# Fold's second half rounded later, the first group's layer-1 blocks in three banks, and two transposes and a residue placed elsewhere

## The chip, the cores and the metric

The kernel runs on one core of one Trainium2 chip. The metric is device time in microseconds (us) of one launch, the median of several. Five engines work side by side, each through its own list of instructions in order, and meet only at semaphores: TensorE (matmuls; the trace shows its weight loads apart, as PEld), VectorE (DVE), ScalarE (ACT), GpSimd (POOL, which here issues the gathers) and SyncE (SP, which issues the other transfers).

## The reference

A small recommender scores 2048 rows. Each row has a user, looked up in a table of 125000 rows, four small fields (hour, gender, age, attribute), and 256 visual numbers.

```python
face = scale[:, None, :] * jnp.tanh(face)            # gender, attribute, age
embeddings = jnp.concatenate([user[:, None, :], hr[:, None, :], face], axis=1)
...
fm = linear_part + second_order[:, None]
vis = visual @ visu_w.T + visu_b                     # 256 -> 64
x = jnp.concatenate([embeddings.reshape(B, 5 * FACE_K), vis], axis=1)
x = jax.nn.relu(x @ w1.T + b1)                       # 384 -> 512
x = jax.nn.relu(x @ w2.T + b2)                       # 512 -> 512
x = x @ w3.T + b3                                    # 512 -> 2
return jax.nn.softmax(fm + x, axis=1)
```

## The kernel before

The 2048 rows go through in 8 groups of 256, each of two tiles of 128. Products of fp32 accuracy are made of reduced fp32r matmuls: every operand is split into a rounded part (`_hi`, made by ScalarE) and the residue (`_lo`, made by VectorE from the original and the rounded part), and three matmuls, hi x hi, lo x hi and hi x lo, are added in PSUM.

The fold: layer 1's weights for the four small fields are multiplied once with the tables themselves (L837), in two halves of 256 columns, one in `ps_fm` and one in `ps_l2[2]`; `fold_half_hi` and `fold_half_lo` round them. From then on these fields enter layer 1 as a product of `fold_hi`/`fold_lo` with `hot_scaled`, a matrix with the scale where a row's code matches.

For every group, in this order:
- `visual_hi`, `visual_lo` split the visual numbers, and `project` (L715) brings them to 64; its two halves of partitions are summed by `projection_rest` (ScalarE, `vis_rest`) and `sum_projection` (VectorE, in `xa_bank(g)`).
- `transpose_users` (L724) puts the gathered user rows beside it; it waits for the gather and for `vis_rest`. `inputs_hi`, `inputs_lo` split the two as `xa_hi`, `xa_lo`.
- `layer1` is four blocks of 128 hidden units, m = 0 to 3: two table matmuls (L732, L733), two of `xa_hi` (L739, L740) and one of `xa_lo` (L743) each, 256 columns wide. Blocks 0 and 1 share the PSUM bank `ps_h[0]`, blocks 2 and 3 share `ps_h[1]`. `hidden_hi` and `hidden_lo` round a bank at a time, 512 columns.
- `layer2` is twelve 512-wide matmuls for each tile (L778, L780, L781); it starts in banks seeded by ScalarE (`seed`) except for the first two tiles, and `output_dots` on VectorE multiplies the result with the two rows of w3.
- `lookups`, `fm_scale` and `fm_take` make the factorisation part.

The groups are overlapped by hand: each engine's list is written out, and in the loop over g from 1 the layer 2 of group g stands beside the layer 1 of group g+1 and the projection of group g+2. The first group is special. Its layer 1 is made while weights still arrive; its layer 2 is `first_layer2`, first all eight matmul pairs with `w2_hi`, k by k for both tiles, then the eight matmuls with `w2_lo` (L802), while ScalarE and VectorE split w2 chunk by chunk (`w2_split`, `w2_rest`). `keep_warm` issues dummy matmuls on zeros.

## Time and profile before

| what | us |
|---|---|
| median of 3 runs | 92.11 (92.01 to 92.55) |
| profiled execution, its own time | 91.95 |
| its span in the trace | 89.5 |
| TensorE busy | 82.3 |
| VectorE busy | 66.3 |
| ScalarE busy | 48.5 |

The span is the time from the first to the last instruction in the trace; the execution's own time has some 2.5 us around it. Busy times overlap, since engines work side by side. A TensorE row's duration holds the matmul's way through the array, so rows overlap, and the distance between two starts is what a matmul costs in a stream.

### The profile page before, as it was taken

Reading aid. Unit: us, or ns where it says so; the run is one execution under the profiler, and the core shown is the slowest. Engines: PE = TensorE matmul, PEld = TensorE weight load, DVE = VectorE, ACT = ScalarE, POOL = GpSimd, SP = SyncE. Lnnn points to the kernel's source line nnn. Section 1 sums busy time; section 2 is a strip of 40 time slices with the busy share of each in tenths; the row PEclk is TensorE's granted clock in tenths of the full one; section 3 lists DMA queues with packets and bytes.
Section 4 is the critical chain, followed back from the end, with each engine's and each line's share of the span. In section 5 each row is a group of like instructions: output and inputs, shape, how many; then the busy total and the mean of one; then the engine's idle time right before and its main releaser. Section 6 shows DMA issues by size and latency. Waiting matters only on the chain.

```text
span 89.5 us, 1445 instructions
## 1 busy us (share of the span) xinstructions
PE 82.3 (92%) x472; PEld 68.1 (76%) x473; DVE 66.3 (74%) x180; ACT 48.5 (54%) x149; POOL 38.6 (43%) x45
## 2 busy tenths in 40 slices
PE   4969998999899899999999999999999999999920
PEld 1345667789889787898789888987898889878910
DVE  1715867999899997498549954994499969088981
ACT  1617449966793975466447644763577150980210
POOL 3575002787787787778778710000009602021110
PEclk9999999999999999999999999999999999999999
DMA  0999999999999998510000000000000000000000
GB/s 7 274 294 206 341 198 332 399 363 304 269 201 136 40 35 24 16 12 1 1 1 1 1 1 0 0 0 0 7 0 0 0 0 0 0 0 7 0 0 7
DMA packets 5288, 7.78 MB, mean 87 GB/s; under 512 B 1621, under 2 KB 2081, under 8 KB 5282
## 3 DMA queue, kind: packets, MB, share of 16 engines
q1 hardware_dynamic: 4256, 7.15, 23.4%
q0 software_dynamic: 1024, 0.54, 17.3%
q8 instruction: 4, 0.07, 0.3%
q14 instruction: 2, 0.02, 0.1%
q10 hardware_dynamic: 2, 0.00, 0.0%
HBM read 7.68 MB, written 0.02 MB: 86 GB/s over the span
## 4 chain that ended last, share of the span: by engine, by line
PE 76%; DVE 11%; DMA 4%; ACT 3%; issue 1%; SPq 1%; ACTq 0%; DVEq 0%
PE ps_l L778 13%; PE ps_l L780 13%; PE ps_l L781 13%; DMA fold_w_sb<-fold_w 4%; PE ps_h L732 4%; PE ps_h L733 4%; PE ps_h L739 4%; PE ps_h L743 3%; PE ps_h L740 3%; PE ps_xa L715 3%; DVE dot_sink L560 3%; PE ps_l L793 2%; PE ps_l L795 2%; PE ps_l L802 2%; PE ps_xa L724 2%; DVE h_lo L542 2%
## 5 line engine op out<-in xcount | busy, mean ns | idle before, releaser
L560 DVE SCALAR_TENSOR_TENSOR dot_sink<-ps_l,out_b 128x512 f32<-128x512 f32 x26 | 16.9, 688 | 9.8 <-PE ps_l L781 9.7
L288 POOL DMA_INDIRECT user_rows<-user_emb,emb_idx x16 | 16.6, 1036 | 13.3 <-DMA w_raw<-w 7.0
L778 PE MATMUL ps_l<-w_hi,h_hi 128*128 128x512 f32 x52 | 21.1, 405 | 0.0
L780 PE MATMUL ps_l<-w_lo,h_hi 128*128 128x512 f32 x52 | 20.5, 395 | 0.0
L781 PE MATMUL ps_l<-w_hi,h_lo 128*128 128x512 f32 x52 | 20.5, 395 | 0.0
L300 POOL DMA_INDIRECT fm_rows<-fm_user,fm_idx x16 | 15.7, 984 | 4.9 <-issue 4.9
L399 ACT ACTIVATE ps_l<-out_b 128x512 f32<-128x512 f32 x15 | 8.9, 596 | 6.5 <-DVE dot_sink L560 6.4
L781 PEld LDWEIGHTS ps_l<-w_hi,h_lo 128*128 128x128 f32 x52 | 9.8, 188 | 2.4
L542 DVE SCALAR_TENSOR_TENSOR h_lo<-ps_h,h_hi 128x512 fp32r<-128x512 f32 x16 | 10.4, 679 | 1.1 <-ACT h_hi L390 1.1
L778 PEld LDWEIGHTS ps_l<-w_hi,h_hi 128*128 128x128 f32 x52 | 9.8, 188 | 1.8
L780 PEld LDWEIGHTS ps_l<-w_lo,h_hi 128*128 128x128 f32 x52 | 9.8, 188 | 1.8
L390 ACT ACTIVATE h_hi<-ps_h 128x512 fp32r<-128x512 f32 x16 | 9.2, 591 | 3.4 <-PE ps_h L743 3.4
L732 PE MATMUL ps_h<-hot_scaled,fold_hi 128*128 128x256 f32 x32 | 9.2, 293 | 0.0
L739 PE MATMUL ps_h<-xa_hi,w_hi 128*128 128x256 f32 x32 | 9.0, 285 | 0.2 <-ACT xa_hi L358 0.2
L733 PE MATMUL ps_h<-hot_scaled,fold_lo 76*128 76x256 f32 x32 | 8.9, 283 | 0.0
L740 PE MATMUL ps_h<-xa_hi,w_lo 128*128 128x256 f32 x32 | 8.9, 280 | 0.0
L358 ACT ACTIVATE xa_hi<-ps_xa,visw_in 128x256 fp32r<-128x256 f32 x7 | 3.3, 473 | 10.2 <-PE ps_xa L724 8.1
L743 PE MATMUL ps_h<-xa_lo,w_hi 128*128 128x256 f32 x32 | 8.6, 280 | 0.0
L308 POOL TENSOR_TENSOR fm_total<-fm_sum,user_rows 128x768 f32<-128x768 f32 x1 | 1.9, 1923 | 15.2 <-DVE fm_sum L549 15.2
L739 PEld LDWEIGHTS ps_h<-xa_hi,w_hi 128*128 128x128 f32 x32 | 6.1, 190 | 0.7 <-issue 0.7
L732 PEld LDWEIGHTS ps_h<-hot_scaled,fold_hi 128*128 128x128 f32 x32 | 6.0, 189 | 0.5 <-DVE hot_scaled L514 0.5
L740 PEld LDWEIGHTS ps_h<-xa_hi,w_lo 128*128 128x128 f32 x32 | 6.1, 190 | 0.0
(121 smaller groups left out, 165.1 us busy)
## 6 DMA issues: line engine op xcount, KB each, us to landing
vis_in<-visual SPq DMA_DIRECT2D x8, 256.0 KB, 7.0
lookup_in<-lookup_inputs SPq DMA_DIRECT2D x8, 256.0 KB, 8.0
w_raw<-w SPq DMA_DIRECT2D x4, 256.0 KB, 7.5
out_b<-out_rows SPq DMA_DIRECT2D x1, 768.0 KB, 8.1
fold_w_sb<-fold_w SPq DMA_DIRECT2D x1, 512.0 KB, 3.8
user_rows<-user_emb,emb_idx POOLq DMA_INDIRECT x16, 8.2
w_raw<-hidden_w SPq DMA_DIRECT2D x1, 256.0 KB, 5.9
fm_rows<-fm_user,fm_idx POOLq DMA_INDIRECT x16
```

Of the source, the lines that this page charges most:

```text
L288: nc.gpsimd.indirect_dma_start(out=user_rows[:, t, :], out_offset=None, in_=user_emb, in_offset=bass.IndirectOffsetOnAxis(ap=emb_idx[:, t: ...
L300: nc.gpsimd.indirect_dma_start(out=fm_rows[:, t, :], out_offset=None, in_=fm_user, in_offset=bass.IndirectOffsetOnAxis(ap=fm_idx[:, t:t + ...
L542: nc.vector.scalar_tensor_tensor(out=r(h_lo[:, parity, 2 * j:2 * j + 2, :]), in0=ps_h[j][:], scalar=0.0, in1=h_hi[:, parity, 2 * j:2 * j + ...
L560: last = nc.vector.scalar_tensor_tensor(out=dot_sink[:, tile % 4, j, :], in0=rows, scalar=0.0, in1=w3_b[:, j, :], op0=ALU.max, op1=ALU.mul ...
L732: nc.tensor.matmul(o, r(fold_hi[:, mc]), r(hot_scaled[:, parity, :]), start=start, stop=False)
L733: nc.tensor.matmul(o, r(fold_lo[0:ROWS_A, mc]), r(hot_scaled[0:ROWS_A, parity, :]), start=False, stop=False)
L739: nc.tensor.matmul(o, r(w1_hi[:, mc]), r(xa_hi[:, parity, :]), start=False, stop=False)
L740: nc.tensor.matmul(o, r(w1_lo[:, mc]), r(xa_hi[:, parity, :]), start=False, stop=False)
L743: last = nc.tensor.matmul(ps_h[m // 2][:, m % 2, :], r(w1_hi[:, m * P:(m + 1) * P]), r(xa_lo[:, parity, :]), start=False, stop=stop)
L778: nc.tensor.matmul(o, hi, r(w2_hi[:, k, :]), start=(k == 0 and tile < ADDED_TILES), stop=False, skip_group_check=True)
L780: nc.tensor.matmul(o, hi, r(w2_lo[:, k, :]), start=False, stop=False, skip_group_check=True)
L781: last = nc.tensor.matmul(o, r(h_lo[:, parity, k, tc]), r(w2_hi[:, k, :]), start=False, stop=(k == KT - 1), skip_group_check=True)
```

## The change

- On ScalarE and VectorE the fold's second half is rounded after the first group's visual numbers and scales, where it was rounded ahead of them. Three of six dummy matmuls behind the fold are gone.
- The first group's layer-1 blocks lie in three banks: block 0 in `ps_h[0]`, block 1 in `ps_h[1]`, blocks 2 and 3 in `ps_fm`. They are rounded in three parts, `first_hi` and `first_lo`: block 0 alone, block 1 alone, 2 and 3 together, each with its count on a semaphore. The projection of group 1 goes to `ps_xa`, since `ps_fm` is taken. The dummy matmul in front of the first layer 2 is gone.
- The transposes of group 1 follow the first pair of `w2_lo` matmuls; `projection_rest(1)` and `sum_projection(1)` follow the splitting of w2.
- The transposes of group 2 follow the first three matmuls of layer 2 of group 1.
- In the pass g = 1 of VectorE's loop, `visual_lo(3)` is ahead of the output dots.

```diff
         def xa_bank(g):
-            return ps_fm if g == 1 else ps_xa
+            return ps_xa
+        def first_bank(m):
+            return ps_h[m][:, 0, :] if m < 2 else ps_fm[:, (m - 2) * GROUP:(m - 1) * GROUP]
+        def first_part(n):
+            return (ps_h[n][:, 0, :], slice(n, n + 1)) if n < 2 else (ps_fm[:], slice(2, 4))
...
+            def first_hi(n):
+                bank, ks = first_part(n)
+                act.wait_ge(first_ready, n + 1)
+                nc.scalar.activation(r(h_hi[:, 0, ks, :]).rearrange("p k r -> p (k r)"), bank,
+                                     ACT.Relu).then_inc(first_hi_done, 1)
...
             fold_half_hi(0)
-            fold_half_hi(1)
             visual_hi(0, 0)
             round_scale(0, 0)
+            fold_half_hi(1)
             projection_rest(0)
...
             visual_hi(1, 1)
-            hidden_hi(0, 0, 0)
+            first_hi(0)
             w2_split(0)
-            hidden_hi(0, 0, 1)
+            first_hi(1)
             w2_split(1)
-            projection_rest(1)
+            first_hi(2)
             w2_split(2)
             w2_split(3)
+            projection_rest(1)
...
             fold_half_lo(0)
-            fold_half_lo(1)
             visual_lo(0, 0)
             merge_scale(0, 0)
             scaled_hot(0, 0)
+            fold_half_lo(1)
             sum_projection(0)
...
             visual_lo(1, 1)
-            hidden_lo(0, 0, 0)
+            first_lo(0)
+            first_lo(1)
             w2_rest(0)
-            hidden_lo(0, 0, 1)
+            first_lo(2)
             w2_rest(1)
-            sum_projection(1)
             w2_rest(2)
             w2_rest(3)
+            sum_projection(1)
...
-            keep_warm(6, ps_l2[0][:])
+            keep_warm(3, ps_l2[0][:])
...
+            pe.wait_ge(xa_lo_done, 1)
+            for m in range(KT):
+                if m >= 2:
...
+                last = nc.tensor.matmul(first_bank(m), r(w1_hi[:, m * P:(m + 1) * P]), r(xa_lo[:, 0, :]),
+                                        start=False, stop=(m != 2))
+                if m != 2:
+                    last.then_inc(first_ready, 1)
             project(1, 1)
-            keep_warm(1, ps_l2[0][:])
             first_layer2()
```

Three places in the engines' lists show what moves.

TensorE, the first group's layer 1 behind its tables, before (`xa_hi` and `xa_lo` are the group's inputs, `ps_h0` and `ps_h1` the two banks):

```order
L739 MATMUL ps_h0<-xa_hi,w1_hi 128x256 [waits xa_hi_done,w1_lo_done]
L740 MATMUL ps_h0<-xa_hi,w1_lo 128x256
L739 MATMUL ps_h0<-xa_hi,w1_hi 128x256
L740 MATMUL ps_h0<-xa_hi,w1_lo 128x256
L743 MATMUL ps_h0<-xa_lo,w1_hi 128x256 [waits xa_lo_done]
L743 MATMUL ps_h0<-xa_lo,w1_hi 128x256
L739 MATMUL ps_h1<-xa_hi,w1_hi 128x256
L740 MATMUL ps_h1<-xa_hi,w1_lo 128x256
L739 MATMUL ps_h1<-xa_hi,w1_hi 128x256
L740 MATMUL ps_h1<-xa_hi,w1_lo 128x256
L743 MATMUL ps_h1<-xa_lo,w1_hi 128x256 [waits xa_lo_done]
L743 MATMUL ps_h1<-xa_lo,w1_hi 128x256
```

The same place in the change:

```order
L887 MATMUL ps_h0<-xa_hi,w1_hi 128x256 [waits xa_hi_done,w1_lo_done]
L889 MATMUL ps_h0<-xa_hi,w1_lo 128x256
L887 MATMUL ps_h1<-xa_hi,w1_hi 128x256
L889 MATMUL ps_h1<-xa_hi,w1_lo 128x256
L898 MATMUL ps_h0<-xa_lo,w1_hi 128x256 [waits xa_lo_done]
L898 MATMUL ps_h1<-xa_lo,w1_hi 128x256
L894 MATMUL ps_fm<-xa_hi,w1_hi 128x256
L896 MATMUL ps_fm<-xa_hi,w1_lo 128x256
L898 MATMUL ps_fm<-xa_lo,w1_hi 128x256
L894 MATMUL ps_fm<-xa_hi,w1_hi 128x256
L896 MATMUL ps_fm<-xa_hi,w1_lo 128x256
L898 MATMUL ps_fm<-xa_lo,w1_hi 128x256
```

Block 1 went from `ps_h0` to `ps_h1`, blocks 2 and 3 to `ps_fm`, and the two `xa_lo` matmuls of blocks 0 and 1 now end different banks.

TensorE, in the first layer 2, around the transposes of group 1 (the rows with `ident,user_rows`), before:

```order
L795 MATMUL ps_l2_0<-w2_hi,h_lo 128x512
L793 MATMUL ps_l2_1<-w2_hi,h_hi 128x512
L795 MATMUL ps_l2_1<-w2_hi,h_lo 128x512
L724 MATMUL ps_fm<-ident,user_rows 64x128 [waits vis_rest_done,user_in1]
L724 MATMUL ps_fm<-ident,user_rows 64x128
L793 MATMUL ps_l2_0<-w2_hi,h_hi 128x512 [waits w2_hi_done2,h_lo_done]
```

And in the change:

```order
L824 MATMUL ps_l2_1<-w2_hi,h_lo 128x512
L829 MATMUL ps_l2_0<-w2_lo,h_hi 128x512 [waits w2_lo_done0]
L829 MATMUL ps_l2_1<-w2_lo,h_hi 128x512
L752 MATMUL ps_xa<-ident,user_rows 64x128 [waits vis_rest_done,user_in1]
L752 MATMUL ps_xa<-ident,user_rows 64x128
L829 MATMUL ps_l2_0<-w2_lo,h_hi 128x512 [waits w2_lo_done1]
```

The transposes moved from the middle of the `w2_hi` matmuls to behind the first two `w2_lo` matmuls, and from `ps_fm` to `ps_xa`.

VectorE, the pass g = 1 of the loop, from `xa_lo` of group 2 on, before (`hidden2`, `dot_sink` are the output dots of tiles 1 and 2):

```order
L536 SCALAR_TENSOR_TENSOR xa_lo<-ps_xa,visw_in,xa_hi 128x256 [waits xa_hi_done]
L557 TENSOR_TENSOR hidden2<-ps_l2_1,out_b 128x512 [waits l2_ready]
L560 SCALAR_TENSOR_TENSOR dot_sink,mlp<-hidden2,out_b 128x512 [waits dve_step]
L560 SCALAR_TENSOR_TENSOR dot_sink,mlp<-hidden2,out_b 128x512
L560 SCALAR_TENSOR_TENSOR dot_sink,mlp<-ps_l2_2,out_b 128x512 [waits l2_ready]
L560 SCALAR_TENSOR_TENSOR dot_sink,mlp<-ps_l2_2,out_b 128x512
L525 TENSOR_TENSOR vis_lo<-vis_in,vis_hi 128x512 [waits vis_hi_done]
L549 TENSOR_TENSOR fm_sum<-ps_fm,face_scaled 128x128 [waits fm_face_done]
```

And in the change:

```order
L554 SCALAR_TENSOR_TENSOR xa_lo<-ps_xa,visw_in,xa_hi 128x256 [waits xa_hi_done]
L543 TENSOR_TENSOR vis_lo<-vis_in,vis_hi 128x512 [waits vis_hi_done]
L582 TENSOR_TENSOR hidden2<-ps_l2_1,out_b 128x512 [waits l2_ready]
L585 SCALAR_TENSOR_TENSOR dot_sink,mlp<-hidden2,out_b 128x512 [waits dve_step]
L585 SCALAR_TENSOR_TENSOR dot_sink,mlp<-hidden2,out_b 128x512
L585 SCALAR_TENSOR_TENSOR dot_sink,mlp<-ps_l2_2,out_b 128x512 [waits l2_ready]
L585 SCALAR_TENSOR_TENSOR dot_sink,mlp<-ps_l2_2,out_b 128x512
L574 TENSOR_TENSOR fm_sum<-ps_fm,face_scaled 128x128 [waits fm_face_done]
```

`vis_lo` of group 3 went from behind the dots to ahead of `hidden2`.

## Rows read from the trace of the kernel before

**Rows 1.** Stretches: us; busy us PE, PEld, DVE, ACT, POOL; clock; DMA share; GB/s.
```profile
14.77:20.69 5.92, 5.92 (x27) 4.76 (x27) 5.83 (x13) 5.05 (x15) 4.37 (x4) 1.00 1.04 373
...
31.30:85.60 54.30, 54.19 (x320) 46.93 (x318) 40.93 (x114) 28.26 (x97) 21.22 (x24) 1.00 0.13 4
```

**Rows 2.** TensorE's matmuls in order of time: start us, us, engine, line, operation.
```profile
13.87 0.39 PE L715 MATMUL ps_fm<-vis_hi,visw_both 128*128 128x256 f32 x2
14.10 0.39 PE L715 MATMUL ps_fm<-vis_lo,visw_both 128*128 128x256 f32 x2
14.77 0.50 PE L793 MATMUL ps_l<-w_hi,h_hi 128*128 128x512 f32 x1 [0.28 <-DVE h_lo L542]
...
20.69 0.28 PE L732 MATMUL ps_h<-hot_scaled,fold_hi 128*128 128x256 f32 x1
...
23.82 0.27 PE L765 MATMUL ps_fm<-tab_lo,hot 76*128 76x132 f32 x1
24.41 0.38 PE L724 MATMUL ps_xa<-ident,user_rows 128*64 128x128 f32 x2 [0.31 <-ACT vis_rest L352]
...
30.25 0.39 PE L715 MATMUL ps_xa<-vis_hi,visw_both 128*128 128x256 f32 x2
30.98 0.51 PE L715 MATMUL ps_xa<-vis_lo,visw_both 128*128 128x256 f32 x2 [0.33 <-DVE vis_lo L525]
31.32 0.39 PE L778 MATMUL ps_l<-w_hi,h_hi 128*128 128x512 f32 x1
```

**Rows 3.** VectorE in order of time, same columns.
```profile
14.63 0.68 DVE L573 TENSOR_TENSOR w_lo<-w_raw,w_hi 128x512 fp32r<-128x512 f32 x1
...
19.66 0.48 DVE L536 SCALAR_TENSOR_TENSOR xa_lo<-ps_fm,visw_in,xa_hi 128x256 fp32r<-128x256 f32 x1
...
20.66 0.29 DVE L616 TENSOR_TENSOR tab_lo<-tab,tab_hi 76x132 fp32r<-76x132 f32 x1
...
22.81 0.69 DVE L542 SCALAR_TENSOR_TENSOR h_lo<-ps_h,h_hi 128x512 fp32r<-128x512 f32 x1
23.90 0.69 DVE L542 SCALAR_TENSOR_TENSOR h_lo<-ps_h,h_hi 128x512 fp32r<-128x512 f32 x1 [0.41 <-ACT h_hi L390]
...
30.23 0.69 DVE L525 TENSOR_TENSOR vis_lo<-vis_in,vis_hi 128x512 fp32r<-128x512 f32 x1
```

**Rows 4.** ScalarE in order of time, same columns.
```profile
6.75 0.38 ACT L404 ACTIVATE fold_hi<-ps_fm 128x256 fp32r<-128x256 f32 x1 [0.69 <-PE ps_fm L837]
...
7.90 0.62 ACT L345 ACTIVATE vis_hi<-vis_in 128x512 fp32r<-128x512 f32 x1
...
11.81 0.47 ACT L358 ACTIVATE xa_hi<-ps_xa,visw_in 128x256 fp32r<-128x256 f32 x1 [0.94 <-PE ps_xa L724]
12.18 0.62 ACT L345 ACTIVATE vis_hi<-vis_in 128x512 fp32r<-128x512 f32 x1
13.39 0.60 ACT L390 ACTIVATE h_hi<-ps_h 128x512 fp32r<-128x512 f32 x1 [0.58 <-PE ps_h L743]
13.88 0.62 ACT L408 ACTIVATE w_hi<-w_raw 128x512 fp32r<-128x512 f32 x1
...
18.61 0.63 ACT L345 ACTIVATE vis_hi<-vis_in 128x512 fp32r<-128x512 f32 x1 [0.76 <-DMA vis_in<-visual]
...
20.04 0.31 ACT L447 ACTIVATE tab_hi<-tab 76x132 fp32r<-76x132 f32 x1
```

**Rows 5.** In order of time: the second gather's issue, and TensorE's weight loads.
```profile
4.71 0.94 POOL L288 DMA_INDIRECT user_rows<-user_emb,emb_idx  x1 [0.30 <-issue]
...
11.04 0.19 PEld L733 LDWEIGHTS ps_h<-hot_scaled,fold_lo 76*128 76x128 f32 x1
11.36 0.14 PEld L724 LDWEIGHTS ps_xa<-ident,user_rows 128*64 128x64 f32 x2
```

**Rows 6.** DMA issues from 4.6 to 4.8 us: queue, count, us to landing.
```profile
user_rows<-user_emb,emb_idx POOLq DMA_INDIRECT x1, 6.6
```

**Rows 7.** TensorE's matmuls in order of time, the fold's.
```profile
5.62 1.10 PE L837 MATMUL ps_fm<-fold_w_sb,early 128*128 128x256 f32 x4 [0.69 <-DMA fold_w_sb<-fold_w]
```

More of the change, by code:

```diff
@@ L201, in rec_program @@
         h_ready = sem("h_ready")
+        first_ready = sem("first_ready")
+        first_hi_done = sem("first_hi_done")
+        first_lo_done = sem("first_lo_done")
         h_hi_done = sem("h_hi_done")
@@ L388, in hidden_hi @@
             def hidden_hi(g, parity, j):
-                act.wait_ge(h_ready, g * 2 + j + 1)
+                act.wait_ge(h_ready, (g - 1) * 2 + j + 1)
                 nc.scalar.activation(r(h_hi[:, parity, 2 * j:2 * j + 2, :]), ps_h[j][:],
                                      ACT.Relu).then_inc(h_hi_done, 1)
+            def first_hi(n):
[3 more added lines that the diff above has]
+                                     ACT.Relu).then_inc(first_hi_done, 1)
             def seed(tile):
@@ L540, in hidden_lo @@
             def hidden_lo(g, parity, j):
-                dve.wait_ge(h_hi_done, g * 2 + j + 1)
+                dve.wait_ge(h_hi_done, (g - 1) * 2 + j + 1)
                 nc.vector.scalar_tensor_tensor(out=r(h_lo[:, parity, 2 * j:2 * j + 2, :]), in0=ps_h[j][:],
@@ L544, in hidden_lo, with first_lo @@
                                                op0=ALU.max, op1=ALU.subtract).then_inc(h_lo_done, 1)
+            def first_lo(n):
+                bank, ks = first_part(n)
+                dve.wait_ge(first_hi_done, n + 1)
+                nc.vector.scalar_tensor_tensor(out=r(h_lo[:, 0, ks, :]).rearrange("p k r -> p (k r)"), in0=bank,
+                                               scalar=0.0, in1=h_hi[:, 0, ks, :].rearrange("p k r -> p (k r)"),
+                                               op0=ALU.max, op1=ALU.subtract).then_inc(first_lo_done, 1)
             def fm_take(g, parity):
@@ L630, in _ @@
                 if g == 1:
+                    visual_lo(3, 1)
                     output_dots(1)
                 output_dots(2 * g)
-                visual_lo(g + 2, parity)
+                if g > 1:
+                    visual_lo(g + 2, parity)
                 fm_take(g, parity)
@@ L766, in lookups, with layer2 @@
                 last.then_inc(fm_ready, 1)
-            def layer2(g, parity, t):
+            def layer2(g, parity, t, users=None):
                 tile = 2 * g + t
@@ L775, in layer2 @@
                     if t == 0 and k % 2 == 0:
-                        pe.wait_ge(h_lo_done, g * 2 + k // 2 + 1)
+                        pe.wait_ge(h_lo_done, (g - 1) * 2 + k // 2 + 1)
                     hi = r(h_hi[:, parity, k, tc])
@@ L782, in layer2 @@
                                             stop=(k == KT - 1), skip_group_check=True)
+                    if k == 0 and users is not None:
+                        transpose_users(users)
                 last.then_inc(l2_ready, 1)
@@ L787, in first_layer2 @@
                 for k in range(KT):
-                    if k % 2 == 0:
-                        pe.wait_ge(h_lo_done, k // 2 + 1)
+                    pe.wait_ge(first_lo_done, min(k, 2) + 1)
                     pe.wait_ge(w2_hi_done[k], 1)
@@ L805, in first_layer2 @@
                             last.then_inc(l2_ready, 1)
+                    if k == 0:
+                        transpose_users(1)
             def last_layer2(half):
@@ L849, in _ @@
                 pe.wait_ge(fold_lo_done, m // 2 + 1)
-                layer1_tables(m, 0, start=(m % 2 == 0))
+                nc.tensor.matmul(first_bank(m), r(fold_hi[:, m * P:(m + 1) * P]), r(hot_scaled[:, 0, :]),
+                                 start=(m < 3), stop=False)
+                nc.tensor.matmul(first_bank(m), r(fold_lo[0:ROWS_A, m * P:(m + 1) * P]),
+                                 r(hot_scaled[0:ROWS_A, 0, :]), start=False, stop=False)
             pe.wait_ge(ident_in, 16)
@@ L855, in _ @@
             pe.wait_ge(xa_hi_done, 1)
-            for j in range(2):
-                for m in (2 * j, 2 * j + 1):
-                    layer1_hi(m, 0)
-                pe.wait_ge(xa_lo_done, 1)
-                for m in (2 * j, 2 * j + 1):
-                    layer1_lo(m, 0, stop=(m % 2 == 1))
+            for m in range(2):
+                nc.tensor.matmul(first_bank(m), r(w1_hi[:, m * P:(m + 1) * P]), r(xa_hi[:, 0, :]), start=False,
+                                 stop=False)
+                nc.tensor.matmul(first_bank(m), r(w1_lo[:, m * P:(m + 1) * P]), r(xa_hi[:, 0, :]), start=False,
+                                 stop=False)
+            pe.wait_ge(xa_lo_done, 1)
+            for m in range(KT):
+                if m >= 2:
+                    nc.tensor.matmul(first_bank(m), r(w1_hi[:, m * P:(m + 1) * P]), r(xa_hi[:, 0, :]), start=False,
+                                     stop=False)
+                    nc.tensor.matmul(first_bank(m), r(w1_lo[:, m * P:(m + 1) * P]), r(xa_hi[:, 0, :]), start=False,
+                                     stop=False)
+                last = nc.tensor.matmul(first_bank(m), r(w1_hi[:, m * P:(m + 1) * P]), r(xa_lo[:, 0, :]),
+                                        start=False, stop=(m != 2))
+                if m != 2:
+                    last.then_inc(first_ready, 1)
             project(1, 1)
-            keep_warm(1, ps_l2[0][:])
             first_layer2()
@@ L869, in _ @@
             lookups(0, 0)
-            transpose_users(2)
             for g in range(1, GROUPS - 2):
                 parity = g % 2
-                layer2(g, parity, 0)
+                layer2(g, parity, 0, users=(2 if g == 1 else None))
                 lookups(g, parity)
```

2 lines of the change are left out of this document (removed).

## The prediction

> **What bounds the kernel now.** I read the busy time by stretches first [rows 1]: from 31.30 to 85.60 us TensorE is busy 54.19 of 54.30 us, so that part is a fixed block of matmuls. The end behind it hangs on its last matmul. A change in front of 31.30 is therefore worth what it moves the first matmul of that block, the layer-2 row at 31.32 us [rows 2]. In the stretch from 14.77 to 20.69 VectorE, too, is busy 5.83 of 5.92 us [rows 1]; it has no spare time there to hide anything in.
>
> Then I read TensorE's rows in time [rows 2] and looked for starts that lie further apart than the work between them. From the middle of the first group on there are three such places:
> - Before the first layer 2. The last projection pair starts at 14.10, pairs start 0.23 apart (13.87, 14.10), so TensorE could go on at 14.33. It runs one dummy matmul and waits for `h_lo` until 14.77: 0.44 us.
> - Before the transposes of group 2. The last lookup starts at 23.82; half a pair's 0.23 later, at 23.93, the next matmul was possible; the transposes start at 24.41, behind `vis_rest`: 0.48 us.
> - In the projection of group 3. Its first pair starts at 30.25, so layer 2 could follow 0.47 later at 30.72; the second pair waits until 30.98 for `vis_lo` and layer 2 starts at 31.32: 0.60 us. VectorE is late there because `vis_lo` of group 3 stands behind four output dots [rows 3] (its last row, 30.23).
>
> Together 0.44 + 0.48 + 0.60 = 1.52 us. The change touches all three.
>
> **Part one: the fold's second half rounded later.** ScalarE rounds the second half between `fold_hi` and `vis_hi`. Without it in front, `vis_hi` of group 0 can start when the first `fold_hi` ends, 6.75 + 0.38 = 7.13 instead of 7.90 [rows 4]: up to 0.77 us earlier, and behind it the residue, projection and hot rows. Three dummies taken away keep TensorE's queue from delaying that. But the step after it, the transposes of group 0, needs the gathered user rows. The second gather is issued at 4.71 [rows 5] and lands 6.6 us later [rows 6], at 11.31; the transposes' first weight load starts at 11.36, 0.32 after the load before it, where half a pair's 0.23 would do [rows 5]. So they wait for the gather already, and the change does not move the gather: its queue, POOL's, has the same rows. I cost part one at nothing: what is gained in front becomes idle time of some 0.8 us ahead of 11.36. The cover is the gather; without it the part is worth up to 0.77 us. A loss I see only through the clock (below).
>
> **Part two: three banks, and the first two blocks alone.** Layer 1's matmuls are the same twelve, so TensorE's free time stays 14.33, now without the dummy. Block 0 ends one matmul earlier than two blocks did: `h_hi` starts at 13.39 - 0.12 = 13.27. At 128x256 I take 0.38 for it, the `fold_hi` row's [rows 4], and for the residue 0.48, the 128x256 `xa_lo` row's [rows 3]; both read PSUM at that size. With two hand-offs of 0.03, `h_lo` of block 0 is ready at 14.19, and layer 2 starts at 14.33: the 0.44 is won. If the narrow operations cost what the wide ones do, 0.60 and 0.69, it is ready at 14.62 and 0.15 is won. Block 1 stands on ScalarE behind a 128x512 weight rounding of 0.49 (pitch as from 13.39 to 13.88): `h_hi` at about 14.05, `h_lo` done near 14.95, and its layer-2 block starts at 14.33 + 0.94 = 15.27. It is in time.
>
> VectorE gets one operation more. Block 1's residue starts at about 14.45, takes some 0.40 of the engine, and the first w2 residue follows at 14.85 where it stood at 14.63. The list from there to `xa_lo` of group 1 has the same operations, only reordered: 19.66 - 14.63 = 5.03 [rows 3]. So `xa_lo` starts at 19.88 and ends at 20.36. TensorE would be free at 14.33 + 5.92 = 20.25 (14.77 to 20.69 in [rows 2]) and starts layer 1 of group 1 at 20.40: a new wait of 0.15, and 0.29 kept of 0.44.
>
> **Part three: group 1's transposes placed later.** They stood after eight layer-2 matmuls, and now follow eighteen (two of them of `w2_lo`). A matmul is 5.92 / 25 = 0.237 (24 of them, and the two short transposes counted as one), so they come at 14.33 + 18 x 0.237 = 18.60. `xa_hi` follows 0.45 after the transposes' load (11.36 to 11.81): 19.05, when before `vis_hi` of the next group, a later row of the queue, had already run from 18.61. Behind it in ScalarE's queue are `vis_hi` of group 2 (0.37 later, as 11.81 to 12.18), the tanh and squares of the lookup tables, and `tab_hi` (1.43 behind `vis_hi`, 18.61 to 20.04): 20.85, ended 21.16 [rows 4]. Who waits is VectorE's `tab_lo`: 21.18 instead of 20.66, and everything queued behind it, above all the two output dots of tile 0 and then `h_lo` of group 1, moves with it: 22.81 + 0.52 = 23.33, done at 24.02 [rows 3]. The late transposes so cost more on VectorE than on TensorE.
>
> **Part four: group 2's transposes inside layer 2.** They no longer stand in front of layer 2 of group 1, so the wait for `vis_rest` goes. What is late next is that `h_lo`: TensorE would be free 23.93 - 20.69 = 3.24 after 20.40, at 23.64, and starts at 24.06: a new wait of 0.42. The transposes then follow after three matmuls, near 24.8, by which time `vis_rest` (ScalarE's row after the second `h_hi`, some 0.3 earlier than before) is done.
>
> **Part five: `vis_lo` of group 3 ahead of the dots.** Its input `vis_hi` is done before the dots begin, so it runs near 27.1 and the projection near 29.9 finds it ready: the 0.60 goes. The dots come 0.6 later instead. Who waits for them are ScalarE's seeds of two layer-2 banks and, in its queue behind these, `h_hi` of group 2 and `vis_rest` of group 3. Their cover is layer 2 of group 1's second tile, 12 x 0.237 = 2.84 us long, which stands between that projection and the transposes of group 3: 0.6 fits into it, and I cost it at nothing. Were that cover too short, the rest of the 0.6 would be paid there.
>
> **Sum.** 1.52 - 0.15 - 0.42 = 0.95 us. The profiled execution took 91.95 us (span 89.5), which gives 91.00; the median of the runs shown is 92.11, 0.16 above it, which gives 91.16. Ends: with no new wait 1.52, 90.6; with narrow operations as dear as wide ones, and the `tab_lo` delay growing by the same 0.3, about 0.4, 91.7.
>
> **The rivals.**
> - *Part one pays after all.* If the load at 11.36 was late for another reason than the gather, the front moves 0.77 and the sum is 1.72: 90.4. For it: the gap is only 0.2 us. Against it: the landing comes within 0.05 of the load.
> - *The queues eat it.* VectorE is full from 14.77 to 20.69, and the change adds an operation and a later `xa_hi`. If the new waits in front of group 1's two layers grow to the whole 0.92 of the first two places, only the 0.60 is left: 91.5. If half of the 0.6 by which the dots are late is then paid at `vis_rest` of group 3 as well, 91.8. Against it: VectorE has a gap of 0.41 before the second `h_lo` of group 1 (the row at 23.90, [rows 3]), which takes most of the delay for what stands behind it.
> - *The clock falls, and the kernel is slower.* Part one opens a hole of about 0.8 us in front of 11.36, and three dummies fewer fill the stretch. The granted clock is 1.00, the 2.4 GHz level, in both stretches of [rows 1]. The longest hole shown behind the first dummies is the 0.69 before the fold's matmuls [rows 7], and matmuls ran on at full pace. If the hole took the clock to 1.2 GHz until layer 2 starts, the sixteen 256-wide matmuls of layer 1 and the projection, at half of 0.23 each, would take twice their 1.85 us: +1.85 against -0.95, 93.0. It decides from the point where the two are equal, about 1 us of slowed work. The Trainium skill (TensorE: Matmul & The Clock Gate, What's actually happening) says that the throttled clock is the default and activity releases it, which speaks against taking dummies out; by that rule this rival would come true if activity here were too little. The trace speaks for neither: the row of the 0.69 us hole shows one hole behind which the pace held, and no longer one.
>
> **How the numbers follow.** The forecast, a gain of 0.7 to 1.35, gets 0.58; part one paying, or no new wait at all, 0.13; queues eating it, 0.22; the clock or another loss, 0.07. The range takes in all but the last and the outer half of the others: 90.4 to 91.8. One per cent, about what a measurement of this kernel can tell from no change, is 0.92 us, a time of 91.19: my forecast lies just beyond it, so its cases divide about 0.39 to 0.19. Faster by over 1%: 0.39 + 0.13 = 0.52; within: 0.19 + 0.22 = 0.41; slower: 0.07.
>
> **What would show it.** Right: the transposes' load of group 0 still at 11.3 to 11.4, with TensorE idle in front of it; layer 2's first matmul near 14.3; `tab_lo` near 21.1 with VectorE idle before it; layer 2 of group 1 waiting for `h_lo` near 24.1; no wait in the projection of group 3; the row of 31.32 near 30.4. Wrong: the load of group 0's transposes near 10.5 (part one pays), a granted clock under 1.00 or 256-wide matmuls 0.23 apart after 11.4, or a wait on `vis_rest` before the transposes of group 3.

## The result and the profile after

The changed kernel takes 90.91 us (median of 4 runs, 90.89 to 91.44) beside 92.26 us for the kernel before (4 runs, 92.01 to 92.55): a ratio of 0.9866, 95% interval [0.9818, 0.9915], or 1.24 us. The forecast was 91.16, a gain of 0.95. Executions more than 1.5% above the fastest of the same kernel are in no ratio; this matters for two experiments below, six gathers first (seven of its twelve executions, the profiled one among them) and the early fold without a gather (its profiled one).

The profiled execution took 90.93 us with a span of 88.8. Its stretches, cut at the places that answer to [rows 1] (us; busy us of PE, PEld, DVE, ACT, POOL; clock; DMA share; GB/s), first the first layer 2, last the block of matmuls at the end:

```profile
14.02:20.32 6.30, 6.13 (x29) 4.50 (x27) 6.04 (x13) 4.56 (x13) 3.95 (x4) 1.00 1.04 396
...
30.67:84.83 54.16, 54.16 (x320) 46.87 (x318) 41.39 (x116) 29.25 (x99) 20.93 (x25) 1.00 0.15 5
```

The last block is as dense as before, and its clock is the same. It begins at 30.67, not 31.32. TensorE's matmuls in front of it, in order of time, the rows that answer to [rows 2]:

```profile
10.50 0.28 PE L879 MATMUL ps_fm<-hot_scaled,fold_lo 76*128 76x256 f32 x1
11.09 0.38 PE L752 MATMUL ps_xa<-ident,user_rows 128*64 128x128 f32 x2 [0.30 <-issue]
...
13.79 0.39 PE L743 MATMUL ps_xa<-vis_lo,visw_both 128*128 128x256 f32 x2
14.02 0.47 PE L822 MATMUL ps_l<-w_hi,h_hi 128*128 128x512 f32 x1
...
18.38 0.38 PE L752 MATMUL ps_xa<-ident,user_rows 128*64 128x128 f32 x2
...
20.32 0.35 PE L760 MATMUL ps_h<-hot_scaled,fold_hi 128*128 128x256 f32 x1 [0.17 <-DVE xa_lo L554]
...
23.53 0.28 PE L793 MATMUL ps_fm<-tab_lo,hot 76*128 76x132 f32 x1
23.93 0.47 PE L806 MATMUL ps_l<-w_hi,h_hi 128*128 128x512 f32 x1
...
25.04 0.41 PE L752 MATMUL ps_xa<-ident,user_rows 128*64 128x128 f32 x2 [0.17 <-DMA user_rows<-user_emb,emb_idx]
...
30.20 0.40 PE L743 MATMUL ps_xa<-vis_hi,visw_both 128*128 128x256 f32 x2
30.44 0.40 PE L743 MATMUL ps_xa<-vis_lo,visw_both 128*128 128x256 f32 x2
30.67 0.39 PE L806 MATMUL ps_l<-w_hi,h_hi 128*128 128x512 f32 x1
```

Read the distances between starts. The first layer 2 follows the last projection pair after 0.23: nothing is waited for. Layer 1 of group 1 starts 6.30 behind it, 5.92 before: a new wait. Layer 2 of group 1 starts 0.40 behind the last lookup, where half a pair's 0.11 would do. The projection of group 3 runs through, 0.24 and 0.23. At 25.04 stands a wait that the prediction did not name: group 2's transposes wait for their gather.

VectorE in the same stretch, the rows that answer to [rows 3], with the first group's two narrow residues ahead of them:

```profile
13.39 0.42 DVE L567 SCALAR_TENSOR_TENSOR h_lo<-ps_h,h_hi 128x256 fp32r<-128x256 f32 x1 [0.17 <-ACT h_hi L407]
14.18 0.42 DVE L567 SCALAR_TENSOR_TENSOR h_lo<-ps_h,h_hi 128x256 fp32r<-128x256 f32 x1 [0.37 <-ACT h_hi L407]
14.52 0.68 DVE L598 TENSOR_TENSOR w_lo<-w_raw,w_hi 128x512 fp32r<-128x512 f32 x1
...
19.69 0.48 DVE L554 SCALAR_TENSOR_TENSOR xa_lo<-ps_xa,visw_in,xa_hi 128x256 fp32r<-128x256 f32 x1
...
20.93 0.29 DVE L642 TENSOR_TENSOR tab_lo<-tab,tab_hi 76x132 fp32r<-76x132 f32 x1 [0.17 <-ACT tab_hi L465]
...
23.09 1.28 DVE L560 SCALAR_TENSOR_TENSOR h_lo<-ps_h,h_hi 128x512 fp32r<-128x512 f32 x2
...
26.89 0.69 DVE L543 TENSOR_TENSOR vis_lo<-vis_in,vis_hi 128x512 fp32r<-128x512 f32 x1
```

`vis_lo` of group 3 now runs at 26.89, 3.3 us ahead of the projection that needs it (before, it ran at 30.23, [rows 3]).

One more number does not stand in any row. The execution's own time is 2.13 us longer than its span, where it was 2.45. That holds in every execution: 2.38 to 2.58 in 65 executions of the kernel before (mean 2.46), 2.04 to 2.19 in ten of the changed one (mean 2.10). So 0.36 us of the gain lies outside the span. Within it, the medians are 89.7 before and 88.8 after, the means 89.65 and 88.94: a gain of 0.7 to 0.9.

### The profile page after: what moved, and what is told of

Read it like the earlier page. It is cut to its first block, busy times and chain, and to the rows that moved or that the text cites. A ratio compares the mean times of both kernels' runs of the same rounds, so it can differ in the third digit from the quotient of the medians.

```text
span 88.8 us, 1442 instructions
## 1 busy us (share of the span) xinstructions
PE 82.7 (93%) x469; PEld 67.8 (76%) x469; DVE 66.5 (75%) x181; ACT 48.6 (55%) x150; POOL 37.7 (42%) x45
## 4 chain that ended last, share of the span: by engine, by line
PE 67%; DMA 19%; SPq 6%; DVE 2%; issue 2%; POOL 1%; ACT 0%; ACTq 0%; DVEq 0%
PE ps_l L806 13%; PE ps_l L809 13%; PE ps_l L808 13%; DMA w_raw<-w 10%; DMA user_rows<-user_emb,emb_idx 9%; PE ps_h L760 4%; PE ps_h L761 3%; PE ps_h L767 3%; PE ps_h L771 3%; PE ps_h L768 3%; PE ps_xa L743 3%; PE ps_fm L793 2%; PE ps_xa L752 2%; PE ps_fm L792 1%; SPq L270 1%
## 5 line engine op out<-in xcount | busy, mean ns | idle before, releaser
L401 ACT ACTIVATE h_hi<-ps_h 128x512 fp32r<-128x512 f32 x14 | 8.0, 590 | 2.0 <-PE ps_h L771 2.0
L560 DVE SCALAR_TENSOR_TENSOR h_lo<-ps_h,h_hi 128x512 fp32r<-128x512 f32 x14 | 8.9, 677 | 0.2 <-ACT h_hi L401 0.2
L760 PE MATMUL ps_h<-hot_scaled,fold_hi 128*128 128x256 f32 x28 | 8.2, 293 | 0.2 <-DVE xa_lo L554 0.2
L761 PE MATMUL ps_h<-hot_scaled,fold_lo 76*128 76x256 f32 x28 | 7.9, 283 | 0.0
L767 PE MATMUL ps_h<-xa_hi,w_hi 128*128 128x256 f32 x28 | 7.9, 283 | 0.0
L768 PE MATMUL ps_h<-xa_hi,w_lo 128*128 128x256 f32 x28 | 7.9, 280 | 0.0
L771 PE MATMUL ps_h<-xa_lo,w_hi 128*128 128x256 f32 x28 | 7.8, 280 | 0.0
L852 PE MATMUL ps_l<-warm 128*128 128x512 bf16 x16 | 6.1, 523 | 0.0
L760 PEld LDWEIGHTS ps_h<-hot_scaled,fold_hi 128*128 128x128 f32 x28 | 5.3, 188 | 0.6 <-DVE hot_scaled L532 0.6
L543 DVE TENSOR_TENSOR vis_lo<-vis_in,vis_hi 128x512 fp32r<-128x512 f32 x8 | 5.5, 688 | 0.2
```

Source lines behind the costliest of these rows:

```text
L760: nc.tensor.matmul(o, r(fold_hi[:, mc]), r(hot_scaled[:, parity, :]), start=start, stop=False)
L761: nc.tensor.matmul(o, r(fold_lo[0:ROWS_A, mc]), r(hot_scaled[0:ROWS_A, parity, :]), start=False, stop=False)
L767: nc.tensor.matmul(o, r(w1_hi[:, mc]), r(xa_hi[:, parity, :]), start=False, stop=False)
L768: nc.tensor.matmul(o, r(w1_lo[:, mc]), r(xa_hi[:, parity, :]), start=False, stop=False)
L771: last = nc.tensor.matmul(ps_h[m // 2][:, m % 2, :], r(w1_hi[:, m * P:(m + 1) * P]), r(xa_lo[:, parity, :]), start=False, stop=stop)
```

## The experiments

The start of group 0's transposes moves by up to 1.2 us from trace to trace, with the arrival of the first transfers. To compare traces I therefore use two things: tr0, that start, which takes in all that comes before, and F, the distance from tr0 to the row that opens the last block (31.32 before). F holds the effect of the order behind tr0, but it moves a little by itself: with the same order behind tr0, the kernel before, the one with spare semaphores and the one with the fold late alone have 19.93, 19.92 and 20.13 (in the last, VectorE comes later to `vis_lo` of group 3). A difference of 0.2 in F between two single traces so shows nothing. "Outside" is the execution's own time minus its span. All are of the profiled execution, in us; ratio and median are of the timed runs.

| kernel | ratio [95%] | median | tr0 | F | outside |
|---|---|---|---|---|---|
| before | 1 | 92.26 | 11.39 | 19.93 | 2.45 |
| changed | 0.9866 [0.9818, 0.9915] | 90.91 | 11.09 | 19.58 | 2.13 |
| changed again | 0.9864 [0.9819, 0.9908] | 90.86 | 12.18 | 19.25 | 2.07 |
| changed, `vis_lo` behind dots | 0.9933 [0.9906, 0.9961] | 91.52 | 11.61 | 19.98 | 2.14 |
| before, late parts only | 0.9909 [0.9876, 0.9942] | 91.21 | 11.51 | 19.07 | 2.43 |
| first parts only | 0.9934 [0.9908, 0.9960] | 91.56 | 11.88 | 20.02 | 2.04 |
| changed, fold early | 0.9927 [0.9897, 0.9957] | 91.35 | 11.17 | 19.25 | 2.08 |
| before, fold late | 0.9958 [0.9930, 0.9985] | 91.82 | 11.30 | 20.13 | 2.46 |
| no gather, fold late | 0.9826 [0.9760, 0.9891] | 90.85 | 11.16 | 19.26 | 2.09 |
| three spare semaphores | 0.9995 [0.9964, 1.0025] | 92.03 | 11.29 | 19.92 | 2.50 |
| changed, tables earlier | 0.9827 [0.9788, 0.9865] | 90.54 | 11.30 | 18.99 | 2.11 |
| changed, short queue | 0.9820 [0.9780, 0.9861] | 90.45 | 10.96 | 18.84 | 2.06 |

Changed again and the early fold agree on F = 19.25 for the changed order; the 19.58 of the changed kernel's own trace holds 0.33 of the wait for group 2's gather, which neither of them shows. The changed order behind tr0 is so worth 19.93 - 19.25 = 0.68.

The span is on record for every timed execution, too. Its mean falls, against the runs of the kernel before beside it, by 0.72 in the changed kernel (the runs of "changed again"), 0.94 with the late parts only, 0.17 with the first parts only and 1.29 with the short queue.

### The residue of group 3 put back

The changed kernel with `visual_lo(3)` behind the output dots again:

```diff
                 elif part == "inputs_lo":
-                    visual_lo(3, 1)
...
-                if g > 1:
-                    visual_lo(g + 2, parity)
+                visual_lo(g + 2, parity)
```

> The changed kernel with vis_lo of group 3 put back behind the output dots. My theory: VectorE ends the dots of tile 2 near 30.1 us, vis_lo then runs to 30.8, and the projection of group 3, whose second pair could start at 30.44 in the changed kernel, waits again: 0.4 us slower than the changed kernel, that is 0.990 of the kernel before. Rival (the projection wait was only the visible end of the gather's wait ahead of it): no slower than the changed kernel by more than 0.1 us, 0.986.

Measured: 0.9933, median 91.52; against the changed kernel's ratio (0.9933 - 0.9866) x 92.26 = 0.62 us lost, where I expected 0.4; the two intervals just overlap, and F bears it out. TensorE's matmuls in order of time, in this kernel:

```profile
30.38 0.40 PE L741 MATMUL ps_xa<-vis_hi,visw_both 128*128 128x256 f32 x2
31.25 0.51 PE L741 MATMUL ps_xa<-vis_lo,visw_both 128*128 128x256 f32 x2 [0.48 <-DVE vis_lo L543]
31.59 0.40 PE L804 MATMUL ps_l<-w_hi,h_hi 128*128 128x512 f32 x1
```

The wait in the projection is back (0.87 from pair to pair, where it runs through in 0.24), and F goes from 19.25 to 19.98. So that place carries about half of the gain.

### The late parts alone, on the kernel before

The kernel before with parts four and five only:

```diff
+                    visual_lo(3, 1)
...
-                visual_lo(g + 2, parity)
+                if g > 1:
+                    visual_lo(g + 2, parity)
...
+                    if k == 0 and users is not None:
+                        transpose_users(users)
...
-            transpose_users(2)
-                layer2(g, parity, 0)
+                layer2(g, parity, 0, users=(2 if g == 1 else None))
```

> The kernel before with two parts alone: vis_lo of group 3 ahead of the dots, and the transposes of group 2 inside layer 2 of group 1; fold, banks, dummies and the transposes of group 1 as before. My theory: the two late waits of 0.48 and 0.60 us go (less what the gather of group 2, landing at 23.6 in the kernel before, leaves) while the 0.44 at the first layer 2 stays: about 1.0 us faster than before, 0.989, so the three banks add at most 0.3 us to the change. Rival (the gain is made in the first group and passed on): 0.5 us or less, 0.995.

Measured: 0.9909, 0.84 us; F falls by 0.86, and nothing changes outside the span. TensorE's matmuls of this kernel, in order of time, at both places:

```profile
23.95 0.27 PE L767 MATMUL ps_fm<-tab_lo,hot 76*128 76x132 f32 x1
24.18 0.47 PE L780 MATMUL ps_l<-w_hi,h_hi 128*128 128x512 f32 x1
...
24.96 0.38 PE L726 MATMUL ps_xa<-ident,user_rows 128*64 128x128 f32 x2
...
30.11 0.40 PE L717 MATMUL ps_xa<-vis_hi,visw_both 128*128 128x256 f32 x2
30.34 0.40 PE L717 MATMUL ps_xa<-vis_lo,visw_both 128*128 128x256 f32 x2
30.58 0.40 PE L780 MATMUL ps_l<-w_hi,h_hi 128*128 128x512 f32 x1
```

The projection runs through, which is the 0.60. The wait of 0.48 for `vis_rest` becomes one of 0.12 in front of layer 2 (24.18 - 23.95 - 0.11). The two late parts alone bring no less in the trace (0.86) than the whole changed order (0.68), and the spans say the same (0.94 and 0.72); neither difference is clear of chance.

### The first parts alone

The changed kernel without parts four and five. What is left is the late fold, the three banks, and the later transposes of group 1.

```diff
-                    visual_lo(3, 1)
...
-                if g > 1:
-                    visual_lo(g + 2, parity)
+                visual_lo(g + 2, parity)
...
+            transpose_users(2)
...
-                layer2(g, parity, 0, users=(2 if g == 1 else None))
+                layer2(g, parity, 0)
```

> The changed kernel without its two late parts: vis_lo of group 3 behind the dots again, the transposes of group 2 in front of layer 2 of group 1 again; fold, three banks, dummies and the transposes of group 1 stay changed. My theory: the first group's layer 2 starts 2.95 us behind the transposes of group 0 instead of 3.38, and this 0.43 us is lost again by the layer 2 of group 1, since tab_lo and h_lo come later: within 0.2 us of the kernel before, 0.998 to 1.002. Rival (the first group's saving is passed on): 0.4 us faster, 0.995.

Measured: 0.9934, 0.61 us, outside of what I expected; yet F is 20.02, 0.09 longer than before. Part of that is a transfer's doing. TensorE's matmuls of this kernel, in order of time, at the transposes of group 2:

```profile
24.40 0.28 PE L791 MATMUL ps_fm<-tab_lo,hot 76*128 76x132 f32 x1
24.98 0.38 PE L750 MATMUL ps_xa<-ident,user_rows 128*64 128x128 f32 x2 [0.31 <-DMA user_rows<-user_emb,emb_idx]
```

TensorE was free at 24.51 and waited 0.47, at the end for the gather. So this trace shows no gain behind tr0, and would show at most 0.38 without that wait. The rival's number (0.995) came out, then, and not its mechanism. The eleven executions in the ratio say where the gain is: 0.40 of it lies outside their spans (2.08 on the mean, 2.48 in the kernel before beside them) and only 0.17 within. The next experiments look at what is in front of tr0.

### The fold early again, and the fold late alone

The changed kernel with the fold's halves rounded together and six dummies, as before:

```diff
+            fold_half_hi(1)
...
-            fold_half_hi(1)
...
-            keep_warm(3, ps_l2[0][:])
+            keep_warm(6, ps_l2[0][:])
```

(`fold_half_lo(1)` moves in the same way.)

> The changed kernel with the fold's second half rounded early again and the six dummies back. My theory: the transposes of group 0 wait for the second gather's landing near 11.0 to 11.3 us either way, so the time equals the changed kernel's within 0.1 us, 0.986 of the kernel before. Rival (part one pays, or the front half of the measured gain is its): 0.6 to 0.8 us slower than the changed kernel, 0.994.

And the kernel before with part one alone, the same lines the other way:

> The kernel before with part one alone: the fold's second half rounded later, three dummies fewer. My theory: the transposes of group 0 stay at the landing of the second gather, so 0.998 to 1.002, and the profile shows a hole of 0.4 us or more in front of their load. Rival (the gather lands earlier in executions without a profile, and part one is what the time beyond the profile's steps comes from): 0.4 us or more faster, 0.995 or less.

Measured: fold early 0.9927, so undoing part one costs (0.9927 - 0.9866) x 92.26 = 0.56 us, with intervals that overlap; fold late alone 0.9958, 0.39 us [0.14, 0.64]. Part one does pay, which I had not expected. The traces show how. Group 0's transposes start when two arms are both there: the last table matmul, 0.12 behind it, and the gather. TensorE's rows of the early fold, then of the fold late alone (each from the fold's matmuls on, in order of time):

```profile
5.43 1.18 PE L866 MATMUL ps_fm<-fold_w_sb,early 128*128 128x256 f32 x4
...
11.05 0.28 PE L879 MATMUL ps_fm<-hot_scaled,fold_lo 76*128 76x256 f32 x1
11.17 0.38 PE L752 MATMUL ps_xa<-ident,user_rows 128*64 128x128 f32 x2
```

```profile
6.23 1.10 PE L837 MATMUL ps_fm<-fold_w_sb,early 128*128 128x256 f32 x4 [1.25 <-DMA fold_w_sb<-fold_w]
...
10.91 0.28 PE L733 MATMUL ps_h<-hot_scaled,fold_lo 76*128 76x256 f32 x1
11.30 0.38 PE L724 MATMUL ps_xa<-ident,user_rows 128*64 128x128 f32 x2
```

With the fold early the tables end 5.74 after the fold's matmuls begin (11.17 - 5.43; 5.66 in the kernel before); with the fold late 4.80 (11.03 - 6.23), and 5.04 and 5.28 in the two traces of the changed kernel. So the step is worth 0.4 to 0.9 on its own arm, unless another transfer is late there. How much of it shows depends on two transfers, and both move from execution to execution: the fold's matmuls start between 5.31 and 6.37, the gather lands between 10.92 and 12.06. In the second trace the weights came late; with the early order the tables would have ended at 6.23 + 5.66 = 11.89, and the transposes started at 11.30. Counted from the fold's second four matmuls, whose start comes behind the weights, the early order's tables end after 4.72 or 4.73 in all four traces that have it. By this estimate the early order would have started the transposes 0 to 0.60 later in the eight traces with the fold late and the gather in place, 0.2 on the mean; and in the four with the fold early the tables end at most 0.1 behind the gather, so that the late fold could win no more there. The traces so account for the lower end of the interval of the 0.39; that it is the arrivals which make all of it in the executions without a profile is argued, not shown.

### Without the first group's gather

The changed kernel, with the first group's user rows brought by two plain transfers of the table's first 256 rows:

```diff
+            for t in range(TILES_PER_GROUP):
+                nc.gpsimd.dma_start(user_rows[:, t, :], user_emb[t * P:(t + 1) * P, :]).then_inc(user_in[0], 16)
-            gather_users(0, 4)
+            gather_users(2, 4)
```

> The changed kernel, but the user rows of group 0 come by two plain transfers of the table's first 256 rows, issued at the start, in place of two gathers (so group 0 gets wrong users). My theory: the gather is what holds the transposes of group 0; without it they follow the table matmuls, and start near 10.6 us instead of 11.1 to 11.6. Of the 0.6 us so won the end keeps 0.2 to 0.5, since w2 and the visual numbers of group 2 land no earlier. Rival (something else holds them): they stay above 11.

And the same with the early fold and six dummies:

> The same two plain transfers for group 0 (wrong users again), with the fold's second half rounded early and six dummies, as in the kernel before. My theory: with the gather out of the way the fold's order decides, and the transposes of group 0 start at 11.2 to 11.3 us, 0.6 us or more later than in the kernel with the same transfers and the fold late; it is 0.2 to 0.5 us slower than that one. Rival (the fold's order is worth nothing anyway): both start their transposes within 0.2 us of each other.

Measured: 0.9826 and 0.9874 [0.9832, 0.9917]; the difference of 0.44 us points the same way as above, but the intervals overlap. TensorE's rows with the fold late:

```profile
11.04 0.28 PE L881 MATMUL ps_fm<-hot_scaled,fold_lo 76*128 76x256 f32 x1
11.16 0.38 PE L754 MATMUL ps_xa<-ident,user_rows 128*64 128x128 f32 x2
```

The hole in front of the transposes is gone (0.12 from row to row, 0.59 in the changed kernel). My expected start near 10.6 missed, since the tables themselves were late: ScalarE waited for the visual numbers.

```profile
7.77 0.63 ACT L358 ACTIVATE vis_hi<-vis_in 128x512 fp32r<-128x512 f32 x1 [0.80 <-DMA vis_in<-visual]
```

With the tables at 11.16 a gather of the usual landing would hardly have shown, so this trace alone does not prove that the gather was the wait. The other traces do: in all twelve with the gather, the transposes start 0.04 to 0.13 behind its landing, wherever that lies from 10.92 to 12.06.

The profiled execution with the early fold took 93.76 us, and I compare nothing with it. It holds one thing that bears on the rival of the clock, TensorE's matmuls of the fold:

```profile
6.81 2.05 PE L868 MATMUL ps_fm<-fold_w_sb,early 128*128 128x256 f32 x4 [1.17 <-DMA fold_w_sb<-fold_w]
8.65 1.91 PE L868 MATMUL ps_l<-fold_w_sb,early 128*128 128x256 f32 x4
```

The second four take 1.91 here and 1.02 or 1.03 in the other thirteen traces: nearly half the pace, behind a hole of 1.17, though the granted clock stands at 1.00. With the first parts alone the same hole was 1.55 long, and the pace was full. What slowed them I do not know.

### The changed kernel again

No edit.

> The changed kernel itself once more, as the measure for the others on this chip. Both theories: 0.985 to 0.990 of the kernel before, and the transposes of group 0 start within 0.15 us of the landing of the second gather.

Measured: 0.9864, median 90.86. Its profiled execution has a later gather: it lands at 4.76 + 7.3 = 12.06, and the transposes start at 12.18, 0.12 behind it, as expected. So it tests the rival of the clock, too. DMA issues from 4.65 to 4.85 us (queue, count, us to landing):

```profile
user_rows<-user_emb,emb_idx POOLq DMA_INDIRECT x1, 7.3
```

TensorE's matmuls behind it, in order of time, and the stretch that holds them (columns as above):

```profile
10.99 0.28 PE L879 MATMUL ps_fm<-hot_scaled,fold_lo 76*128 76x256 f32 x1
12.18 0.38 PE L752 MATMUL ps_xa<-ident,user_rows 128*64 128x128 f32 x2 [0.91 <-issue]
...
13.41 0.28 PE L889 MATMUL ps_h<-xa_hi,w_lo 128*128 128x256 f32 x1
13.53 0.28 PE L887 MATMUL ps_h<-xa_hi,w_hi 128*128 128x256 f32 x1
```

```profile
10.80:15.18 4.38, 3.25 (x25) 2.59 (x24) 2.30 (x5) 2.09 (x6) 0.00 (x0) 1.00 0.99 212
```

The hole is 0.91 us long, more than the longest one shown before (0.69, [rows 7]); behind it the 256-wide matmuls start 0.12 apart and the granted clock is 1.00, the 2.4 GHz level.

### Three spare semaphores

The changed kernel has three semaphores more. To see whether their number moves the time outside the span, the kernel before with three that nothing uses:

```diff
+        spare_sems = [sem(f"spare{n}") for n in range(3)]
```

> The kernel before with three semaphores more that nothing uses, as many as the change adds. In every profile so far the execution's own time is 2.43 to 2.45 us above its span in the kernels built on the one before, and 2.04 to 2.14 in those built on the changed one, whatever their order of work. Theory: that 0.35 us comes with the count of semaphores and not with the order; this kernel shows a difference of some 2.1 us and a time 0.35 us (0.4 per cent) under the kernel before, 0.996. Rival: it keeps 2.45 us and 1.000.

Measured: 0.9995, outside 2.50. Their number is not the cause. The table says where the 0.36 is not: not with the late fold alone (2.46), nor with the late parts alone (2.43). It is in every kernel that has the three banks and the later transposes of group 1, and I have not taken those apart.

### Six gathers first

The changed kernel with group 2's gathers issued ahead of the wait for w2, since its transposes waited for one at 25.04:

```diff
-            gather_users(0, 4)
+            gather_users(0, 6)
...
-            gather_users(4, TILES)
+            gather_users(6, TILES)
```

> The changed kernel with the two gathers of group 2 issued ahead of the wait for the last w2 chunk, so six first. My theory: in the changed kernel the transposes of group 2 wait for that gather from about 24.7 to 25.04; issued some 7 us earlier it is long there, and the kernel gains 0.3 us more, 0.983 of the kernel before. Rival: the gathers share the DMA engines with w2, which lands later by about as much, and nothing is gained or it is slower than the changed kernel.

Measured: 1.0003 [0.9960, 1.0045] by five of the twelve executions, which run from 91.51 to 96.10, median 93.1: the whole gain is lost, at the least. ScalarE's waits in its profiled execution of 93.23 us (what waited for what, us in total, times, longest):

```profile
ACT vis_hi L356 <- DMA vis_in<-visual: 2.4, 2, 2.0
ACT scale_signed L351 <- DMA lookup_in<-lookup_inputs: 2.1, 1, 2.1
```

In this trace ScalarE waits 2.0 and 2.1 us for plain transfers, and in the changed kernel's trace for neither. I take from it only that moving the gathers forward costs the gain, and that late plain transfers are the likeliest way, not a price. The five executions above 94 us have a mean granted clock of 0.964 to 0.982, the other seven 0.989 to 1.000: in those TensorE's clock fell for a time as well, and no trace shows where.

### The tables earlier, and a shorter queue

The first parts win 0.44 at the first layer 2 and give it back at the two starts behind it. If queue order is what gives it back, two edits should keep it. First, on ScalarE, the block of tanh, squares and `tab_hi` ahead of `xa_hi` of group 1, which comes late now:

```diff
-            inputs_hi(1, 1)
-            visual_hi(2, 0)
...
+            inputs_hi(1, 1)
+            visual_hi(2, 0)
```

> The changed kernel with the rounding of the lookup tables on ScalarE ahead of xa_hi of group 1, where ScalarE stood idle for 1.66 us. My theory: tab_lo no longer waits for it, h_lo of group 1 comes about 0.2 us earlier, and layer 2 of group 1 starts 12.6 us behind the transposes of group 0 where it was 12.85: 0.2 us faster than the changed kernel, 0.984. Rival (VectorE's list, not the tables, sets h_lo): no change against the changed kernel, 0.986.

Second, with this, on VectorE everything that group 1 does not wait for moved behind what it waits for; the transposes of group 2 follow nine layer-2 matmuls instead of three:

```diff
-            plain_hot(0, 0)
-            make_hots(1, 1)
+            merge_scale(1, 1)
+            scaled_hot(1, 1)
...
+            plain_hot(0, 0)
+            plain_hot(1, 1)
...
-            output_dots(0)
+            output_dots(0, parts=(0,))
...
+            output_dots(0, parts=(1,))
...
-                    if k == 0 and users is not None:
+                    if k == 2 and users is not None:
```

> That kernel with VectorE's list shortened ahead of what TensorE waits for: the two plain hot rows behind xa_lo of group 1, the second dot of tile 0 behind the first h_lo of group 1; and the transposes of group 2 after nine matmuls of layer 2 in place of three, so that a late gather holds nothing. My theory: the two new waits of the change, about 0.38 us at layer 1 of group 1 and 0.35 us at layer 2 of group 1, go; the last layer-2 row of the front comes 18.5 to 18.7 us behind the transposes of group 0, where the changed kernel has 19.25: 0.6 us faster than the changed kernel, 0.980. Rival (the chain moves to the landings of w2 and of the visual numbers of group 2): 0.2 us at most, 0.984.

Measured: 0.9827 with F = 18.99, then 0.9820 with F = 18.84, a little over the 18.5 to 18.7 that I expected. ScalarE of the first:

```profile
18.16 0.32 ACT L463 ACTIVATE tab_hi<-tab 76x132 fp32r<-76x132 f32 x1
```

`tab_hi` is done before group 1's inputs are there, and no longer follows `xa_hi` and `vis_hi`. Layer 2 of group 1 starts 12.60 behind tr0 (23.90), the 12.6 that I expected. TensorE of the second:

```profile
19.86 0.35 PE L766 MATMUL ps_h<-hot_scaled,fold_hi 128*128 128x256 f32 x1
...
23.06 0.27 PE L799 MATMUL ps_fm<-tab_lo,hot 76*128 76x132 f32 x1
23.17 0.44 PE L812 MATMUL ps_l<-w_hi,h_hi 128*128 128x512 f32 x1
...
29.80 0.40 PE L812 MATMUL ps_l<-w_hi,h_hi 128*128 128x512 f32 x1
```

Layer 1 of group 1 starts 5.91 behind the first layer 2 (19.86 - 13.95), and layer 2 of group 1 0.11 behind the last lookup: neither waits any more. This is the best of the kernels, 90.45 us. Against the changed kernel its median is 0.4 lower; the two intervals overlap, but F, 0.41 shorter, agrees.

## Why the prediction was right, and where it was not

The time came out 0.25 us below the forecast and inside the range. The places and the kind of each wait were as forecast, but only 0.68 us of the gain comes from them, where the sum had 0.95; two terms that stood at nothing were gains, and together they hid that the sum of the waits was too high. That the number came so near is in part luck.

- **The three waits, 1.52.** Right in place. The first layer 2 starts 2.93 behind tr0 (3.38 before): 0.45 of 0.44; it is 2.99 or 3.00, a gain of 0.38, in the other traces of the table with the three banks. Undoing `vis_lo` alone, or doing the late parts alone, shows the 0.60 of the projection. The 0.48 for `vis_rest` is gone in each kernel where the transposes stand inside layer 2.
- **The narrow operations.** Right: `h_hi` 0.38 and `h_lo` 0.42 at 128x256, 0.38 and 0.48 forecast. The first layer 2 found block 1 ready.
- **The new wait at layer 1 of group 1, 0.15.** The mechanism was right, the size was not: 6.30 - 5.92 = 0.38. VectorE's list from the first w2 residue to `xa_lo` took 19.69 - 14.52 = 5.17 instead of 5.03, and the matmul started 0.15 behind the end of `xa_lo` instead of 0.04.
- **The late transposes of group 1, `tab_lo` and `h_lo`.** Right: counted from the first layer 2, the transposes come after 4.36 (forecast 4.27), `tab_lo` after 6.91 (6.85), `h_lo` after 9.07 (9.00).
- **The new wait at layer 2 of group 1, 0.42.** Between 0.29 (23.93 - 23.53 - 0.11) and 0.36, with the first matmul's 0.30 to the next one instead of 0.23.
- **The dots later, at nothing.** Right: the last block is busy 54.16 of 54.16 us, so nobody waits for them.
- **The sum, 0.95.** Behind tr0 it is 0.68, of which the projection is 0.60. All that was won at the first layer 2 and at `vis_rest`, 0.92, was lost again behind them but for 0.08, nearly all of it at the two starts (0.38 and up to 0.36 in the changed kernel's trace): there the rival of the queues came true, and the last two experiments show that it was queue order.
- **Part one, at nothing.** This step failed. It is worth 0.39 [0.14, 0.64] alone. The gather did land as I had read it, and TensorE did wait for it; but I took the cover from one execution in which the two arms ended within 0.1 us of each other (tables 11.28, gather 11.31). In other executions the weights come later, and the early order's tables would have ended up to 0.60 behind the start that the late fold allowed. The rival "part one pays" had the condition wrong (it asked for a cause other than the gather) and held in part.
- **The time around the span, taken as it was.** It fell by 0.36. Nothing in the trace before showed it, and its cause stays open.
- **The clock.** That rival fell here: pace and granted clock held behind a hole of 0.91 us in front of the transposes. The one trace with half the pace has it in the fold, ahead of that place, and with six dummies.
- **Not foreseen:** the wait for group 2's gather at 25.04, 0.33 in this execution; it was issued at 16.70 and landed 8.3 us later. In the other trace of the changed kernel the transposes do not wait for it.

As an account, 0.68 + 0.39 + 0.36 = 1.43 against 1.24 measured; late parts alone 0.86 against 0.84; first parts, with their wait for the gather, -0.09 + 0.39 + 0.36 = 0.66 against 0.61; short queue 1.09 + 0.39 + 0.36 = 1.84 against 1.66; early fold 0.68 + 0.36 = 1.04 against 0.67, the worst. All but the late parts come out 0.05 to 0.4 high. The intervals are some 0.25 to 0.45 us to a side, so each could be chance; a wait that only some executions show, as that for group 2's gather, would do it too. I can't tell which.

## What to carry to other kernels

When two things must both arrive, one trace tells only which came last in that execution: if they are within the spread of a transfer's landing, cost the step between nothing and its full size, not at nothing. A wait removed by reordering in-order queues is kept only if what the same engine owes to the next start does not slide back; list, for each engine, what stands in front of the next thing that the bottleneck engine waits for, and move out what nobody waits for yet. Compare traces from a common event behind the loads, so that the arrival of transfers does not pass for the effect of an edit.
